# Table rows written in parts of 80 and 7 partitions, and an expert's down products in fp32 with its output dims on partitions

## The edit

Three parts. First, the table's rows, scores included, are written in one go at the start of the middle stage by SyncE: six DMAs, of 80 and 7 partitions (the last tile of 86 has 6 behind its 80), eight rows a partition, in place of 24 row writes of 87 or 86 partitions in the table stage and three score writes by ScalarE. Second, the down weights are used as loaded, in fp32, as the stationary operand; the product has the output dims on partitions, 128 in one bank and the other 64 in two column halves of another. ScalarE copies it out, and in the next expert's body, after three of its twelve groups of products, TensorE turns it back (three transposes, three products with `fold`, which also adds the halves). The rounding and remainders of hidden values and down weights are gone. Third, four buffers of token numbers in place of two and a copy, and the list matmuls start two groups later.

```diff
+EVEN = 80
+TURN_BACK_AT, SCALE_AT, LIST_AT = 3, 2, 2
@@ attention_stage
-            nc.scalar.activation(t["d_hi0"], t["d_raw0"], ACT.Identity)
-            nc.gpsimd.tensor_tensor(t["d_lo0"], t["d_raw0"], t["d_hi0"].bitcast(FP32), ALU.subtract)
@@ table_stage
-        @block.sync
-        def _(sp):
-            for c in range(CHUNKS):
-                sp.wait_ge(s("row_ready"), c + 1)
-                for j in range(JT):
-                    n = TP if j < JT - 1 else LAST
-                    at = c * CT + j * TP
-                    sp.dma_start(table[at:at + n, 0:SCORE],
-                                 rows[0:n, j * CHUNKS + c, 0:SCORE]).then_inc(t["table_out"], 16)
@@ middle_stage, sync
+            sp.wait_ge(s("score_rows"), 1)
+            at = table.rearrange("(g t) r -> t g r", t=CT)
+            for low, high in ((0, EVEN), (EVEN, TP)):
+                for j in range(JT):
+                    n = min(high, CT - j * TP)
+                    sp.dma_start(at[j * TP + low:j * TP + n, :, :],
+                                 rows[low:n, j * CHUNKS:(j + 1) * CHUNKS, :]).then_inc(t["table_out"], 16)
@@ middle_stage, scalar
-            act.wait_ge(s("score_rows"), 1)
-            at = table.rearrange("(g t) r -> t g r", t=CT)
-            for j in range(JT):
-                n = TP if j < JT - 1 else LAST
-                nc.scalar.dma_start(at[j * TP:j * TP + n, :, SCORE:ROW],
-                                    rows[0:n, j * CHUNKS:(j + 1) * CHUNKS, SCORE:ROW]).then_inc(t["table_out"], 16)
@@ expert_stage, tensor
-            def down(e, p, one):
-                ...
-                        for i, (xt, wt) in enumerate(((hid_hi, wh), (hid_hi, wl), (hid_lo, wh))):
-                            last = nc.tensor.matmul(down_b[b][0:n, :], xt[:, f, slots], wt[:, f, :],
+            def down(e, p):
+                ...
+                w = d_raw[p]
+                for f in range(FET):
+                    pe.wait_ge(s("hid_ready"), FET * e + f + 1)
+                    last = nc.tensor.matmul(main_b, w[:, f, 0:MAIN], hid[:, f, :], start=(f == 0), stop=(f == FET - 1),
+                                            skip_group_check=True)
+                last.then_inc(s("down_done"), 1)
+                for f in range(FET):
+                    half = f % 2
+                    last = nc.tensor.matmul(tail_b[half * TAIL:(half + 1) * TAIL, :], w[:, f, MAIN:D], hid[:, f, :],
+                                            start=(f < 2), stop=(f >= FET - 2), skip_group_check=True)
+                last.then_inc(s("down_done"), 1)
+
+            def turn_back(e):
+
+                pe.wait_ge(s("y_kept"), 2 * e + 2)
+                for b in range(3):
+                    n = THIRDS[b]
+                    slots = slice(b * SLOTP, b * SLOTP + n)
+                    nc.tensor.transpose(y_b[b][0:n, 0:MAIN], y_main[:, slots], ident)
+                    last = nc.tensor.matmul(y_b[b][0:n, MAIN:D], y_tail[:, slots], t["fold"], start=True, stop=True,
+                                            skip_group_check=True)
+                    last.then_inc(s("y_turned"), 1)
@@ expert_stage, vector
                 if after:
                     split_rows(e + 1)
                     for j in (2, 3):
                         split_weights(e + 1, 1 - p, j)
+                if after >= 2:
+                    split_weights(e + 2, p, 0)
                 if after == 3:
                     one_hot(e + 3, 1 - p)
-                if after:
-                    for j in range(2):
-                        split_down(e + 1, 1 - p, j)
-                if after >= 2:
-                    split_weights(e + 2, p, 0)
```

More of the change, by code:

```diff
@@ L129, in _ @@
                     load(it * 2 + p, p)
-            later = ("ident", "headmask", "clsmask", "attn_w", "gate_w", "shared_gu", "shared_d", "before", "same",
+            later = ("ident", "fold", "headmask", "clsmask", "attn_w", "gate_w", "shared_gu", "shared_d", "before", "same",
                      "iota", "token_ids", "bitf", "bitu")
@@ L718, in _, with table_stage @@
             nc.gpsimd.tensor_tensor(t["gu_lo0"], t["gu_raw0"], t["gu_hi0"].bitcast(FP32), ALU.subtract)
-            nc.gpsimd.tensor_tensor(t["d_lo0"], t["d_raw0"], t["d_hi0"].bitcast(FP32), ALU.subtract)
-def table_stage(nc, t, a, table):
+def table_stage(nc, t, a):
     with ExitStack() as ctx:
@@ L903, in slot_ids_of, with gather_rows @@
     return nc.scalar.activation(t["slot_ids"][p], src.rearrange("p i o b -> p i (o b)"), ACT.Identity)
-def gather_rows(nc, t, p, table):
+def gather_rows(nc, t, p, q, table):
     for b in range(3):
@@ L1168, in gather @@
                 pool.wait_ge(s("ids_ready"), e + 1)
-                gather_rows(nc, t, e, table)
+                gather_rows(nc, t, e, e, table)
             for g in t["got"]:
@@ L1196, in expert_stage @@
         bank, ident = t["bank"], t["ident"]
-        raw, hi, lo = ([(t[f"gu_{kind}{q}"], t[f"d_{kind}{q}"]) for q in range(2)] for kind in ("raw", "hi", "lo"))
-        ids_out = [sb(f"ids_out{p}", [SLOTP, 3], U32) for p in range(2)]
+        raw, hi, lo = ([t[f"gu_{kind}{q}"] for q in range(2)] for kind in ("raw", "hi", "lo"))
+        d_raw = [t[f"d_raw{q}"] for q in range(2)]
         got, ids, ids_b = t["got"], t["ids"], bank[5][0:SLOTP, 480:483]
@@ L1204, in expert_stage @@
         gate = [sb(f"gate{p}", [128, CAP]) for p in range(2)]
-        hid = [sb(f"hid{p}", [128, CAP]) for p in range(2)]
-        hid_hi = sb("hid_hi", [128, FET, CAP], FP32R)
-        hid_lo = sb("hid_lo", [128, FET, CAP], FP32R)
+        hid = sb("hid", [128, FET, CAP])
+        y_main = sb("y_main", [128, CAP])
+        y_tail = sb("y_tail", [128, CAP])
         y = [sb(f"y{p}", [SLOTP, 3, D]) for p in range(2)]
@@ L1210, in expert_stage @@
         x_b = [b[:, 0:CAP] for b in bank[4:6]]
-        down_b = [bank[6][:, 0:D], bank[7][:, 0:D], bank[4][:, 0:D]]
+        main_b, tail_b = bank[6][:, 0:CAP], bank[7][:, 0:CAP]
+        y_b = [bank[6][:, 0:D], bank[6][:, 256:256 + D], bank[7][:, 0:D]]
         PARTS = [range(i, i + 3) for i in range(0, LISTS, 3)]
@@ L1223, in experts @@
         def experts(eng, body):
-            for e in range(2):
+            for e in range(4):
                 body(e, e, 3)
-            with eng.Fori(1, E // 2 - 2) as it:
-                for p in range(2):
-                    body(it * 2 + p, p, 3)
+            with eng.Fori(1, E // 4 - 1) as it:
+                for q in range(4):
+                    body(it * 4 + q, q, 3)
             for e in range(E - 4, E):
-                body(e, e % 2, min(3, E - 1 - e))
+                body(e, e % 4, min(3, E - 1 - e))
         @block.sync
@@ L1237, in load @@
                 sp.wait_ge(s("gu_split"), 4 * (e - 2)) if not least(e, 3) else None
-                sp.dma_start(raw[p][0], a["expert_gu"][e]).then_inc(s(f"gu_loaded{p}"), 16)
-                sp.wait_ge(s("d_split"), 2 * (e - 2)) if not least(e, 3) else None
-                sp.dma_start(raw[p][1], a["expert_d"][e]).then_inc(s(f"d_loaded{p}"), 16)
+                sp.dma_start(raw[p], a["expert_gu"][e]).then_inc(s(f"gu_loaded{p}"), 16)
+                sp.wait_ge(s("down_done"), 2 * (e - 1))
+                sp.dma_start(d_raw[p], a["expert_d"][e]).then_inc(s(f"d_loaded{p}"), 16)
             load(2, 0)
@@ L1277, in gate_up @@
                     pe.wait_ge(s("gu_split"), 4 * e)
-                wh, wl = hi[p][0], lo[p][0]
+                wh, wl = hi[p], lo[p]
                 n_part = 0
@@ L1292, in gate_up @@
                         last.then_inc(s("gate_done" if g == 0 else "up_done"), 1)
-                        if two and n_part < len(PARTS):
-                            list_tokens(e + 2, p, PARTS[n_part])
-                            n_part += 1
-            def down(e, p, one):
-                if not least(e, 1):
[L1300 to L1304, removed]
+                        if two and LIST_AT <= n_part < LIST_AT + len(PARTS):
+                            list_tokens(e + 2, p, PARTS[n_part - LIST_AT])
@@ new lines, in gate_up @@
+                        n_part += 1
+                        if n_part == TURN_BACK_AT and not least(e, 1):
+                            turn_back(e - 1)
+            def down(e, p):
+                if not least(e, 2):
+                    pe.wait_ge(s(f"d_loaded{p}"), loads_of(e, p) - 16)
+                if not least(e, 1):
+                    pe.wait_ge(s("y_ready"), 3 * e)
+                w = d_raw[p]
[9 more added lines that the diff above has]
+                last.then_inc(s("down_done"), 1)
@@ L1305, in down @@
+            def turn_back(e):
+                pe.wait_ge(s("y_kept"), 2 * e + 2)
+                for b in range(3):
                     n = THIRDS[b]
                     slots = slice(b * SLOTP, b * SLOTP + n)
[L1308 to L1314, removed]
-                        for i, (xt, wt) in enumerate(((hid_hi, wh), (hid_hi, wl), (hid_lo, wh))):
```

(105 more changed lines are left out.)

11 lines of the change are left out of this document (4 added, 7 removed).

## The computation

```python
h = tok_ref(x, w, b)                                   # 32 images of 64 patches, 192 dims
h = concatenate([cls_tok, h], axis=1)                  # 65 tokens an image, 2080 in all
h = h + attn_ref(layernorm(h), ...)                    # 12 heads of 16
h = h + ffn_ref(layernorm(h), ...)

def ffn_ref(hidden_states, ...):                       # E = 16 experts, capacity 260
    x = hidden_states.reshape(n, d)                    # (2080, 192)
    scores = sigmoid(x @ gate_weight.T)
    topk_score, topk_ids = top_k(scores.T, capacity)   # each expert picks its 260 tokens
    xg = x[topk_ids]
    gate = silu(einsum('ecd,efd->ecf', xg, Wg))        # 768 hidden dims
    up = einsum('ecd,efd->ecf', xg, Wu)
    out = einsum('ecf,edf->ecd', gate * up, Wd) * topk_score[..., None]
    y = zeros((n, d)).at[topk_ids.reshape(-1)].add(out.reshape(-1, d))
    shared = silu(x @ Ws_g.T) * (x @ Ws_u.T) @ Ws_d.T
    return y + shared
```

## Baseline

| what | us |
|---|---|
| time, median of three | 641.04 |
| the profiled execution, time / span | 641.25 / 639.4 |
| busy TensorE / VectorE / ScalarE / GpSimd | 579.2 / 414.7 / 331.6 / 335.4 |
| table stage, from the first row write issued to the last | 265.0 to 297.4 |
| counting steps apart, 301 to 308 and 313 to 322 us (granted clock 0.50 and 0.52) | 2.32 |
| counting steps apart, about 323 us (granted clock 1.00) | 1.28 |
| middle stage's first gather issued | 368.7 |
| second add issue of consecutive experts | 527.25, 542.05, 556.85 |
| the last three experts' third add issues | 603.44, 616.88, 629.62 |
| TensorE busy in the 40 us from 520 | 39.0 |
| GpSimd's issues of one expert: three gathers, three adds, from 547.46 | 1.31, 1.33, 2.94, 2.59, 2.36, 2.45, each with 0.30 before it |

### Profiler output for the unedited kernel

One profiled execution on the slowest core, in us unless ns is written; L12 is line 12 of the kernel. 1 busy time (PEld: TensorE's weight loads), 2 busy tenths in 40 slices (PEclk: granted clock), 3 DMA queues, 4 the chain that ended last, 5 costly groups with the idle time before them and its releaser, 6 DMA issues. The chain is left out here.

```text
span 639.4 us, 12875 instructions
## 1 busy us (share of the span) xinstructions
PE 579.2 (91%) x4582; PEld 500.1 (78%) x4582; DVE 414.7 (65%) x816; ACT 331.6 (52%) x793; POOL 335.4 (52%) x197
## 2 busy tenths in 40 slices
PE   4999979999999999993899989999999999999980
PEld 4988645777777775663688978999999999999980
DVE  2344556777777774771367624888888888888840
ACT  4666235544445543670233316666766777766730
POOL 4566054322444350430122370788888888888744
PEclk9999979999999999995599979999999999999995
DMA  7449300000000000011100024567666776666211
GB/s 266 133 137 295 136 1 1 2 2 1 0 0 0 0 0 2 20 60 54 10 22 26 26 53 151 166 168 177 185 190 193 192 189 186 178 171 169 37 18 13
DMA packets 49906, 58.00 MB, mean 91 GB/s; under 512 B 33616, under 2 KB 42256, under 8 KB 47824
## 3 DMA queue, kind: packets, MB, share of 16 engines
q1 hardware_dynamic: 13480, 49.43, 23.0%
q0 software_dynamic: 34304, 7.99, 9.3%
q10 hardware_dynamic: 2088, 0.13, 0.4%
HBM read 50.23 MB, written 7.06 MB: 90 GB/s over the span
## 5 line engine op out<-in xcount | busy, mean ns | idle before, releaser
L1503 POOL DMA_INDIRECT y_out<-f_y,f_ids_out x48 | 113.8, 2372 | 29.0 <-issue 16.2
L910 POOL DMA_INDIRECT got<-table,ids x48 | 88.6, 1846 | 33.4 <-PE psum L1270 16.9
L344 POOL TENSOR_TENSOR b_kblk<-b_kT,s_headmask 96x1536 f32<-96x1536 f32 x15 | 41.7, 2780 | 86.7 <-ACT b_kT L517 86.7
L1316 PE MATMUL psum<-d_hi,f_hid_hi 128*87 128x192 f32 (+1 forms) x288 | 73.3, 254 | 0.0
L1316 PE MATMUL psum<-d_lo,f_hid_hi 128*87 128x192 f32 (+1 forms) x288 | 72.5, 252 | 0.0
L1316 PE MATMUL psum<-d_hi,f_hid_lo 128*87 128x192 f32 (+1 forms) x288 | 72.3, 251 | 0.0
L1290 PE MATMUL psum<-f_x_hi,gu_hi 128*128 128x260 f32 x192 | 64.4, 336 | 0.7 <-ACT f_gate L1382 0.7
L1440 DVE TENSOR_TENSOR gu_lo<-gu_raw,gu_hi 128x768 fp32r<-128x768 f32 x60 | 56.2, 957 | 6.0 <-ACT gu_hi L1346 5.4
L1346 ACT ACTIVATE gu_hi<-gu_raw 128x768 fp32r<-128x768 f32 x60 | 50.3, 838 | 17.5 <-PE psum L1316 17.5
L1461 DVE TENSOR_TENSOR f_hid<-f_gate,psum 128x260 f32<-128x260 f32 x96 | 40.6, 424 | 28.2 <-PE psum L1290 23.2
L1290 PE MATMUL psum<-f_x_lo,gu_hi 128*128 128x260 f32 x192 | 54.5, 284 | 0.0
(11 more groups left out here) (183 smaller groups left out, 1603.8 us busy)
## 6 DMA issues: line engine op xcount, KB each, us to landing
gu_raw<-expert_gu_in SPq DMA_DIRECT2D x16, 1536.0 KB, 8.6
d_raw<-expert_d_in SPq DMA_DIRECT2D x16, 576.0 KB, 6.9
a_raw<-patches_in SPq DMA_DIRECT2D x16, 512.0 KB, 4.2
y_out<-d_base SPq DMA_DIRECT2D x20, 78.0 KB
table<-rows SPq DMA_DIRECT2D x16, 87.0 KB
a_tok_w<-tok_w_in SPq DMA_DIRECT2D x1, 768.0 KB, 4.5
got<-table,ids POOLq DMA_INDIRECT x48, 7.1
y_out<-f_y,f_ids_out POOLq DMA_INDIRECT x48, 6.7
```

The costliest lines, as they stand in the source:

```text
L344: eng.tensor_tensor(kblk[par][:, m, :, 0:HH * PATCHES].rearrange("p b (h k) -> p b h k", h=HH), kT[:, m, :, 1:SEQ].unsqueeze(2).broadcast_ ...
L910: nc.gpsimd.indirect_dma_start(out=t["got"][p][0:n, b, :], out_offset=None, in_=table, in_offset=bass.IndirectOffsetOnAxis(ap=t["ids"][p][ ...
L1316: last = nc.tensor.matmul(down_b[b][0:n, :], xt[:, f, slots], wt[:, f, :], start=(f == 0 and i == 0), stop=(f == FET - 1 and i == 2), skip ...
L1503: nc.gpsimd.indirect_dma_start(out=out, out_offset=bass.IndirectOffsetOnAxis(ap=ids_out[p][0:n, b:b + 1], axis=0), in_=y[p][0:n, b, :], in ...
```

## Forecast, written ahead of the run

It took the table stage's barrier and half-clock middle stage, and TensorE and GpSimd both full in the expert stage, as bounds: 641 - 22 - 10 - 1 = 608 us, 8 times in 10 between 599 and 621.

## On the chip

The kernel now needs 4.0% more time.

The changed kernel takes 666.27 us (median of four, 665.13 to 670.03), the kernel before 640.85 us (also of four): a ratio of 1.0402, 95% interval 1.0355 to 1.0448. It is 25 us slower, where 33 us faster was forecast.

A forecast was written before the change was run, and what follows sets the result against it.

The forecast's parts named there:

- the part in the expert stage: Expert stage: a period falls from 14.8 to about 14.0 us, over twelve experts 10 us.
- The front part: Table stage's end and middle stage: about 9 us of barrier wait, 2.49 us of gate wait, 10.4 us by full clock; together 22 us.
- VectorE, relieved of 4 us, makes the block earlier: Expert stage: VectorE, with 4 us less work, makes the one-hot block earlier, saving most of TensorE's 0.6 us wait.
- the period of 14.0 us: Expert stage: time per expert falls to about 14.0 us, from 14.8 us with TensorE and GpSimd both full.
- The wait that was to be saved: Expert stage: TensorE's 0.6 us wait for the one-hot block, most of which was to go.
- The down products: Expert stage: twelve fp32 products take at most 2.9 us, turning back about 0.6, against 4.83 us; TensorE gains 1.3 us.
- Later outputs: Expert stage, strongest way to end slower: column halves and later outputs stretch periods over 2 us, clock falls, about 650 us; slower 0.02.
- The bounds of the old stage: Expert stage: GpSimd needs about 13 us for six indirect issues; last adds follow in 13.4 us, waiting for landings, which nothing shortens.
- The small terms: Outside the main stretches: about 1 us from the attention stage's start, nothing from the tail.
- the attention stage's start: Start of the attention stage: about 1 us gained.
- The tail: Kernel's tail: gains nothing.

## Looking back

### Why the prediction was wrong

The part of the change in the table's writes came out as forecast; the part in the expert stage, forecast at 10 us faster, made the kernel 48 us slower. That loss has one main cause and a second one close behind it. The main cause is that VectorE builds the one-hot block too late for TensorE. The change put the block behind a weight remainder that waits for ScalarE's rounding, and that stands behind the end of the down products. TensorE stood still for 2.46 us in each of 13 bodies of the expert stage, 31.9 us in all, and in 7 of them its clock fell to half for a while afterwards. A body took 18.1 us in the mean, 14.9 us before: 14.55 us of work at full clock (14.45 before), the wait of 2.46 us, and 1.0 us for the clock. With the block back ahead of the remainder (and the outputs turned back one group earlier in both kernels) the time went from 654.9 to 635.1 us, some 18 us of it by the clock, which then stayed at 2.4 GHz; without weight loads it went from 650.9 to 623.8 us, at full clock in both.

The second cause is that the outputs leave half a body later than before. With the block put back alone the kernel took 638.3 us at best and 656.2 to 678.0 us in another series, where GpSimd waited 55.1 us for its adds to land. Repairing the main cause alone thus gave back 28 us in two of eight executions, less in three and nothing in the other three.

Put together, from kernels that differ in one step each but the second: 641 us before; 617.9 us with the table part alone; 635.1 us with the expert part as well, but the block early and the outputs one group earlier; 654.9 us with the block late; 666.3 us with the outputs as late as the change has them. That is -23, +17, +20 and +11 us. Of the 17 us, 13 are thirteen periods of 15.8 us in place of 14.8, and 3 come behind them. Starting the list matmuls later still, with the order of the change, wasn't tried.

- **The front part, forecast at -22 us**, was right, mechanism and size: -23 to -24 us with the table part alone. TensorE's 10.0 us at the barrier became 0.3 us, and the middle stage runs at 2.4 GHz from its start, with its first counting steps 1.28 us apart. In the twelve microseconds from 284 us, mostly row writes, those in 80 partitions had a DMA share of 0.54, those in 87 and 86 one of 0.18. The Trainium skill, "DMA: Bandwidth & Descriptors", "Why a DMA increments its semaphore by 16 and not by 1", says that a DMA is spread over the largest number of engines up to 16 that divides the slowest dimension of both its sides. Worked out from it as an estimate, that is 3 engines for 87, 2 for 86 and 16 for 80, and 3 of 16 is a share of 0.19, 2 of 16 one of 0.13. The trace agrees with its 0.18, and its 0.54 is more than 3 engines could give.
- **"VectorE, relieved of 4 us, makes the block earlier"** was the step that failed, and with it the period of 14.0 us. VectorE was relieved (9.4 us of work a body in place of 12.8), but what counts is what stands ahead of the block in its program and what that waits for. The block began 4.1 us after the turn of the rows before and begins 6.8 us after it now. VectorE's part of the diff shows the remainder ahead of the block. ScalarE's rounding, for which the remainder waits, stood behind the end of the down products before as well, but there the block did not depend on it. From the end of the down products, copy, rounding, remainder and block take 0.4 + 0.84 + 0.96 + 2.32 us, about 4.5 us, while TensorE needs the block 2.0 us after they end: 2.5 us of waiting. The times of rounding, remainder and block stand in the trace of before, so most of that sum could have been made. The wait that was to be saved, counted at 0.6 us, was 0.3 to 0.5 us for TensorE's products, 3.8 us in all.
- **The down products, forecast at 2.9 us and 0.6 us for turning back**, were mis-sized. The row from which the cost was taken, eight entries of 260 columns in 1.92 us, counts records, and an fp32 product has two. From start to start, six products with 128 output dims take 2.76 us, six with 64 in two column halves 1.47 us, turning back 0.77 us: 5.0 us for the 4.8 us of the old form. In TensorE's time the fp32 form gains nothing, where 1.3 us a body was forecast. An fp32 product of 260 columns takes 0.46 us (2.76 / 6), where a rounded one starts every 0.12 us. The Trainium skill, "FP8 and Floating Point Precision", "TensorE Precision Notes", gives true fp32 four passes through the array. Worked out from it as an estimate, four times the 0.12 us of a rounded product is 0.48 us; the trace's 0.46 us is near it.
- **"Later outputs" as a risk of 2%** was rated far too low. It was put at over 2 us a period and 650 us, with the clock falling; the period grew by 3.2 us. The outputs now leave in the middle of the next body, so GpSimd issues the next gathers late and TensorE waits for rows (15.6 us with the block early and the outputs one group earlier), and the adds can meet the weight loads, which now leave at the end of the down products: landings of 11 to 14 us instead of 6 to 8, and a period of 17.4 us with no wait for the block. That regime and the late block (17.0 us) are nearly equal bounds, so undoing the late block alone gave anything from 638 to 678 us.
- **The bounds of the old stage** (GpSimd about 13 us of issues, a landing chain of 13.4 us) were read rightly but not carried on: in a stage in which TensorE and GpSimd are both full to a few tenths of a microsecond, outputs half a body later made a new loop (outputs, adds, gathers, turn of the rows) the longest.
- **The small terms** gave nothing. For the attention stage's start 1 us was forecast, but TensorE's work of the table stage ended only 0.3 us earlier than before, and with the table part alone, without that start, the middle stage began 0.4 us earlier than in the changed kernel. The tail was put at no change; what comes behind the thirteen bodies took 54.7 us, 48.8 us before.

### What to carry to other kernels

Before taking an engine's relief as a gain, list for each body what each engine does in order and what the item ahead of the wanted one waits for; an operation moved one place can inherit the wait of another engine. When an output is put off into the next iteration, follow the whole loop to where it meets itself (output, issue, landing, next use) and look at what else is sent at that moment. Where several nearly equal bounds hold a stage, one repair alone may show as a spread of times rather than as a gain, as it did here.

### What the hardware showed that was not expected

- An indirect issue of GpSimd didn't proceed under VectorE's one-hot operation (the forecast had read this pair of rows; what it does to a loop of adds and gathers is new). In the kernel before, the block ran from 550.02 to 552.34 and the gather issued at 550.71 ended at 553.65, 1.3 us later, the length of an undisturbed one; in the kernel with early block and earlier outputs a gather issued at 474.64 ended 1.2 us after the block of 473.94 to 476.26. The Trainium skill, "SBUF — State Buffer", "SBUF: two separate sides", says that a VectorE instruction in a two-port mode or with two inputs in SBUF (the latter only against a GpSimd operation that reads SBUF) and a GpSimd instruction take a shared pair of ports as an exclusive lock for the whole instruction. The block has two inputs in SBUF, and the trace agrees in this case.
- Idle time of 1.65 to 2.46 us, once per 16 to 17 us, was followed in some bodies by half clock and in others not: in the changed kernel 0.83 in the mean of one body and 1.00 in the next. It fell in 7 of 13 bodies behind waits of 2.46 us and, with the outputs one group earlier, in 9 of 13 behind waits of 1.65 us. Without the weight loads no body of the changed kernel lost its clock over 226 us, with waits of 2.46 us. What decides it isn't shown.
- Six fp32 products of 64 dims, in turn in the two column halves, took 1.5 us, against 2.8 us for six with 128 dims: a record starts every 0.12 us and lasts 0.38 us in the one case, every 0.23 us in the other. That the halves run side by side would fit, but no run here puts all of them in one half.
